# 71 instead of 72 blocks in each of two passes over a routed mixture

### What does this kernel compute?

```python
def _moe(tokens, router_w, w1, b1, w2, b2):      # TOP_K = 2, 8 experts
    logits = tokens @ router_w.T
    probs = softmax(logits)
    rw, re = top_k(probs, TOP_K)
    rw = rw / maximum(rw.sum(-1, keepdims=True), 1e-12)
    combine = zeros((N, E)).at[arange(N)[:, None], re].set(rw)
    out = tokens
    for e in range(E):
        h = gelu(tokens @ w1[e] + b1[e])
        y = h @ w2[e] + b2[e]
        out = out + combine[:, e:e + 1] * y
    return out

x = x + gnn(_layernorm(x), adj, ...)
x = x + _moe(_layernorm(x), ...)
```

### Which lines change?

A pass has 71 blocks: the largest number that 16384 tokens spread over 8 experts can fill, (16384 + 8 * 255) // 256. The number is no longer a multiple of eight, so seven ticks of each pass are written out, and eight loop passes of eight blocks follow. The loop's body starts at the tick's place modulo eight: 7 in pass one, 6 in pass two. The counts of the waits follow. In pass one the first block of each loop body waits for one more finished block before its rows are loaded.

```diff
 def two_passes(eng, count, depth, tick, step):
 
-    assert count % step == 0 and depth <= step
+    peel = (count - 1) % step + 1
+    assert depth <= peel
     for k in range(2):
-        for u in range(k * count, k * count + step):
+        first = k * count + peel
+        for u in range(k * count, first):
             tick(Group(eng, u), None)
-        with eng.Fori(k * count + step, (k + 1) * count - 1, step) as i:
+        at = first % step
+        with eng.Fori(first - at, (k + 1) * count - at - 1, step) as i:
             cache = {}
-            for u in range(step):
+            for u in range(at, at + step):
                 tick(Group(eng, u, i, cache), k)
     for u in range(2 * count, 2 * count + depth - 1):
         tick(Group(eng, u), None)
@@
-    NBLK = TOK // BLK + E
+    NBLK = (TOK + E * (BLK - 1)) // BLK
@@
-        assert NBLK == (E + 1) * NROW
+        assert NBLK == (E + 1) * NROW - 1
@@ sync, loads of a block's rows
                     if b.has(NROW):
-                        sp.wait_ge(y_ready, b.n(1 - NROW))
+
+                        early = b.reg is not None and k == 0 and b.off < NROW
+                        sp.wait_ge(y_ready, b.n((2 if early else 1) - NROW))
@@ sync, before the first load of partial sums
                         for i in range(NY):
-                            sp.wait_ge(y_scattered[i], 16 * TB * NBLK // NY)
+                            sp.wait_ge(y_scattered[i], 16 * TB * len(range(i, NBLK, NY)))
@@ gpsimd, at the end
             for i in range(NY):
-                pool.wait_ge(y_scattered[i], 16 * TB * 2 * NBLK // NY)
+                pool.wait_ge(y_scattered[i], 16 * TB * len(range(i, 2 * NBLK, NY)))
@@ vector, pass two
                     if part == 1:
-                        dve.wait_ge(partial_loaded[b.off % NROW], b.n(NROW - b.off % NROW - NBLK, 16 // NROW))
+                        first = NBLK + (b.off - NBLK) % NROW
+                        dve.wait_ge(partial_loaded[b.off % NROW], b.n(NROW - first, 16 // NROW))
```

### What does the profiler show before the change?

How to read it: one execution, slowest core, us unless ns; L and a number is a source line. 1 busy time by engine, 2 the same in 40 slices (tenths; PEclk the granted TensorE clock), 3 DMA queues, 4 the chain that set the end, 5 groups by cost and what they waited for, 6 DMA issues and landing times.

```text
span 1952.2 us, 46298 instructions
## 1 busy us (share of the span) xinstructions
PE 1823.1 (93%) x13636; PEld 1433.5 (73%) x13637; DVE 1678.3 (86%) x5393; ACT 1264.9 (65%) x3147; POOL 786.2 (40%) x665
## 2 busy tenths in 40 slices
PE   5689999999999999999999999999749999899996
PEld 3467777777777777777778777777537777787885
DVE  4677899999999999999999999888758888788886
ACT  1366666666667666676666766655438889766664
POOL 0011122333322433224333233334536666666765
PEclk9899999999999999999999999999869999999998
DMA  4000111122111121111211112112255555477784
GB/s 120 20 30 18 52 39 53 50 66 81 54 51 49 62 84 54 51 49 60 82 59 51 49 55 74 50 42 77 94 159 161 174 171 172 134 233 232 231 237 124
DMA packets 149801, 180.66 MB, mean 93 GB/s; under 512 B 21339, under 2 KB 132957, under 8 KB 149600
## 3 DMA queue, kind: packets, MB, share of 16 engines
q1 hardware_dynamic: 123616, 112.19, 21.3%
q0 software_dynamic: 26112, 67.55, 9.3%
HBM read 99.49 MB, written 84.38 MB: 94 GB/s over the span
## 4 chain that ended last, share of the span: by engine, by line
PE 87%; DVE 5%; issue 2%; ACT 2%; POOL 2%; DMA 1%; SPq 1%; DVEq 0%; POOLq 0%; ACTq 0%
PE D L1328 17%; PE D L1318 16%; PE D L1534 10%; PE D L1516 9%; PE D L1343 8%; PE D L1371 4%; PE D L1296 4%; PE D L1356 3%; PE D L1379 3%; PE D L1309 3%; PE D L1362 3%; PE D L1502 3%; PE D L1303 2%; PE D L1283 1%; POOL partial_sums L581 1%
## 5 line engine op out<-in xcount | busy, mean ns | idle before, releaser
L541 POOL TENSOR_TENSOR prob<-prob,rinv 128x1024 f32<-128x1024 f32 x64 | 124.9, 1951 | 727.1 <-DVE rinv L1112 531.9
L547 POOL DMA_INDIRECT choice_rows<-row_out,slot_now x256 | 254.2, 993 | 153.3 <-DVE row_out L1166 89.4
L603 ACT ACTIVATE prob<-prob,nmx 128x128 f32<-128x128 f32 x512 | 197.7, 391 | 84.7 <-DVE nmx L945 84.7
L1534 PE MATMUL D<-m_w,prob 128*128 x1728 | 222.3, 276 | 16.5 <-issue 13.2
L1318 PE MATMUL D<-w_f,hid 128*128 128x256 f32 x1024 | 226.2, 379 | 0.0
L1318 PEld LDWEIGHTS D<-w_f,hid 128*128 128x128 f32 x1024 | 194.9, 190 | 29.1
L1534 PEld LDWEIGHTS D<-m_w,prob 128*128 128x128 f16 x1728 | 157.0, 97 | 76.4 <-issue 48.9
L581 POOL DMA_INDIRECT partial_sums<-x,idx x144 | 163.8, 1138 | 99.9 <-DVE x L1251 60.5
L581 POOL DMA_INDIRECT out_dram<-x,idx x144 | 164.6, 1143 | 82.2 <-issue 43.1
L746 ACT ACTIVATE prob<-D,m_b 128x256 f16<-128x256 f32 x288 | 120.8, 470 | 90.1 <-PE D L1516 89.1
L1328 PE MATMUL D<-x2s,w_f 128*128 128x512 f16 x768 | 175.7, 379 | 0.0
(11 more groups left out here) (269 smaller groups left out, 4425.4 us busy)
## 6 DMA issues: line engine op xcount, KB each, us to landing
x_in<-in_x_dram SPq DMA_DIRECT2D x32, 512.0 KB, 5.6
x_res<-in_x_dram SPq DMA_DIRECT2D x32, 512.0 KB, 4.8
row_out<-choice_rows SPq DMA_DIRECT2D x36, 260.0 KB
row_out<-choice_rows SPq DMA_DIRECT2D x36, 258.0 KB
x<-choice_rows SPq DMA_DIRECT2D x18, 260.0 KB, 2.9
x<-choice_rows SPq DMA_DIRECT2D x18, 258.0 KB, 3.4
hb<-partial_sums SPq DMA_DIRECT2D x18, 256.0 KB
yb<-partial_sums SPq DMA_DIRECT2D x18, 256.0 KB
```

What stands on the lines that cost most here:

```text
L541: return pool.tensor_tensor(prob[:, jj], prob[:, jj], rinv[:, jj].unsqueeze(2).to_broadcast([P, 8, P]), ALU.mult)
L547: pool.indirect_dma_start(out=slots[k], in_=row_out[:, g.par(), j, FROM[k]:FROM[k] + WIDTH[k]], in_offset=None, out_offset=bass.IndirectOf ...
L603: last = act.activation(prob[:, jj, i], prob[:, jj, i], ACT.Exp, bias=nmx[:, jj, i:i + 1], scale=float(1 / np.sqrt(HD)), accum_out=rsum[:, ...
L1534: last = pe.matmul(D2[:, b.par() * 512 + j * D:b.par() * 512 + (j + 1) * D], hS[:, b.par(), p, c, j * P:(j + 1) * P], m_w[:, 1, a, ds(e * ...
```

### How fast was the old version?

| what | value |
|---|---|
| median of 3 runs | 1960.58 us |
| profiled execution | 1953.93 us, span 1952.2 us |
| TensorE busy over the span | 1823.1 us, 93% |
| VectorE busy | 1678.3 us, 86% |
| ScalarE busy | 1264.9 us, 65% |
| GpSimd busy | 786.2 us, 40% |
| first matmul of the mixture | 1443.9 us |
| last first-layer matmuls of the mixture | begin by 1934.3 us |

### What happened to the run time?

The kernel needs nearly the same time, 0.26% less.

| | before | after |
|---|---|---|
| median | 1958.71 us (8 runs) | 1953.2 us (8 runs) |
| profiled execution, its span | 1953.93 us, 1952.2 us | 1952.26 us, 1950.5 us |
| ratio of the times | | 0.9974, 95% interval 0.9963 to 0.9984 |
| TensorE's second-layer matmuls | 1728 | 1704 |

The ratio on 1958.7 us is 5.1 us less, with 3.1 to 7.2 us as its interval.

What follows compares the result with a forecast made beforehand. TensorE was taken to set the mixture stage's pace, with nothing idle to absorb a removed block. One block fewer per pass, about 6.7 us together, gave 1960.6 - 6.7 = 1953.9 us, range 1949.5 to 1958.5.

Steps and rivals of the forecast that it cites:

- The price of a block: Mixture stage on TensorE: one block fewer per pass gives back about 3.31 us and 3.4 to 3.5 us, together about 6.7 us.
- The pass boundary: Between the passes: TensorE's 4.63 us wait for the last scatter and first partial sums stays, counted as nothing.
- The later release of one row load: Pass one, once per loop pass: still leaves about six ticks of 3.4 us against loads of 2.9 to 3.4 us; not seen.
- the tail: End of the span, after the last blocks: forecast as unchanged.
- the shorter table: Table two columns shorter per operation on one partition: forecast to give a fraction of a microsecond.
- the case that had 0.33: Whole kernel: the outcome "within", a change inside the 0.3% bound, given chance 0.33.
- The prediction's own adverse case: Rotated loop bodies restart worse at each wrap: 0.6 us in each of 16 loop passes, 9.6 us, time 1963.5 us; slower 0.05.

### Why was the prediction right, and where its sum was off?

**The cause.** The kernel is 5.1 us faster (ratio 0.9974, interval 0.9963 to 0.9984) because each pass runs one blank block fewer on TensorE, the engine that paces the mixture: it is busy in 26 of every 27 us of the loops. The profile counts 1704 second-layer matmuls for 1728, two blocks of twelve; the scatter queue moves the same 67.55 MB as before, so the two blocks produced nothing. Two experiments show that the blocks are the cause. With 79 blocks per pass, the eight more written out and the loops left alone, the kernel took 2007.12 us, 55 us above the changed kernel, or 3.46 us for each of 16 blank blocks. And with all 72 blocks in the new layout (loop bodies that begin one or two ticks earlier, ticks written out behind them, and the later row load) it took 1959.96 us, 2.9 us more than before (1.0 to 5.1); against that kernel the two blocks fewer are worth 8.0 us (5.1 to 10.9).

**The price of a block.** The forecast took 3.31 us in pass one and 3.4 to 3.5 us in pass two from the starts of successive second-layer groups, 6.7 us together. The second figure rests on one interval of 3.53 us just behind the boundary; 56 blocks of that pass averaged 3.35 us. The added blocks gave 3.46 us each (3.2 to 3.7), 6.9 us for two: this term held. The shortest round in the trace after the change, 1711.18 to 1714.24 us, is 3.06 us, with no idle time noted: 1.31 us for each twelve matmuls and 0.44 us for the transposes. By the Trainium skill, "TensorE: Matmul & The Clock Gate", section "Wait — 56ns, not 53.3ns?", a matmul at the full clock takes its columns at 2.4 GHz and about 2.5 ns; for 256 columns that makes an estimate of 109 ns, 1.31 us for twelve. The trace agrees: 1712.49 less 1711.18 us is 1.31 us, at a granted clock of 1.00.

**What was counted as nothing.** The pass boundary kept its wait: TensorE stood 4.63 us before and 4.60 us after. The later release of one row load per loop pass of pass one, made alone in the kernel before, gave 0.9991 (0.9981 to 1.0001). From the last first-layer group to the end of the span there are 19.1 us before and 18.7 us after, so the tail is nearly as it was. The fraction of a microsecond forecast for the shorter table is not shown by any run: the mixture's first second-layer group starts anywhere from 1448.84 to 1453.87 us in the profiled executions.

**What was mis-sized.** The sum forecast 6.7 us, 0.34%; the runs show 5.1 us, 0.26%. The chances put 0.62 on a gain of more than 0.3%, and the measured middle lies on the other side of that bound, in the case that had 0.33. The interval reaches from 3.1 to 7.2 us and so excludes neither 6.7 us nor 0.3%, but the middle is 1.6 us short. The missing term is the new loop layout: the sum took the rate of the remaining blocks as unchanged, and the layout alone, with all 72 blocks, cost 2.9 us (1.0 to 5.1). Traces of single executions put the time into the loops. Seven loop passes of each pass, 112 blocks, took 378.33 us before, 380.07 us after, and 381.06 us with 72 blocks in the new layout. The 1.74 us between the first two must not be taken to the tenth, as the kernel before with only the later load took 377.44 us.

**How it costs is open.** The prediction's own adverse case was a restart of each loop pass that is 0.6 us worse. It is not that: the tick that crosses a restart averaged 3.90 and 3.74 us in the two passes before, 3.90 and 3.79 us after, 0.4 us in all 14 restarts together. Nor is a cost seen of the place of the bodies alone (with 71 blocks and seven loop passes, bodies in line, which begin at a multiple of eight as before, and turned bodies, which begin at 7 and 6 modulo eight as in the changed kernel, took 1948.36 and 1948.35 us), nor of the later load alone. A comparison over the same 96 blocks, from the thirteenth to the sixty-first second-layer group of each pass, with six restarts in each pass, does sort the kernels in two:

| kernel | pass one, us | pass two, us | together |
|---|---|---|---|
| before | 163.33 | 160.57 | 323.90 |
| before with the later load | 161.61 | 161.72 | 323.33 |
| 71 blocks, seven loop passes, in line | 162.89 | 161.45 | 324.34 |
| 71 blocks, seven loop passes, turned | 162.09 | 161.89 | 323.98 |
| the changed kernel | 163.18 | 161.75 | 324.93 |
| 72 blocks, new layout | 163.40 | 162.24 | 325.64 |
| 79 blocks, eight more written out | 163.27 | 162.59 | 325.86 |
| 79 blocks, ninth loop pass | 162.54 | 163.19 | 325.73 |

By their sums the last four average 1.65 us more than the first four, and every one of them is above every one of the first. They share turned bodies, the later load and eight or more loop passes. The later load stands in pass one only, while 1.03 of the 1.65 us are in pass two, so the load is a doubtful cause. Turned bodies with eight loop passes and without the later load were not tried, and each row is one execution.

**Why the time came out so near.** 1953.9 us was forecast and 1953.2 us measured, and that is in part luck, as two small errors met. The three runs known at the time had a median of 1960.58 us and all eight have 1958.71 us, 1.9 us lower, while the gain was smaller than forecast by about as much. The ratio is the better test of the sum than the time.

### What carries over to other kernels?

Where a loop's count was rounded up for convenience, price the surplus iteration on the pacing engine: a blank block cost 3.46 us here, a whole round of TensorE. When such a change also moves the seam between written-out and looped ticks, test the seam with the count left alone; here it cost 2.9 us (1.0 to 5.1), against 6.9 us for the two blocks. For a gain of a quarter of a per cent, do not compare two profiled spans: a stage that was not touched differed by 3.6 us between them.

### What did the runs show beyond the expectation?

A loop restart is visible and costs. In the windows of seven loop passes, the 14 ticks of the changed kernel that cross a restart average 3.85 us between second-layer groups and the 98 others 3.33 us, so a restart costs 0.52 us; in the kernel before it is 3.82 and 3.32 us, 0.50 us. The long tick moved with the loop body, from between the thirteenth and fourteenth group to between the twelfth and thirteenth of pass one, so it belongs to the restart and not to a block. The timeline of TensorE around one of them in pass two, 1738.13 to 1742.06 us, 3.93 us:

```profile
1738.13 1.53 PE L1540 MATMUL D<-m_w,prob 128*128 x12 [0.29 <-issue]
1739.49 0.60 PE L1508 MATMUL D<-ident,x 128*128 128x128 f32 x4
1740.13 1.53 PE L1522 MATMUL D<-x1s,m_w 128*128 128x256 f16 x12
1742.06 1.60 PE L1540 MATMUL D<-m_w,prob 128*128 x12 [0.40 <-issue]
```

The transposes start 1739.49 us and the first layer 0.64 us later, where it is 0.44 us in straight code, and 0.40 us of idle time put down to issue follow before the next second-layer group. The Trainium skill, "Advanced Engine Details and Errata", section "Control Flow Timing", has 51 ns for a branch that is always taken and 108 ns for one that compares; no run here shows a branch by itself, and the 0.52 us between the two kinds of tick is more than both together.

Seven loop passes instead of eight, with the ticks written out, took 1948.4 us, the fastest time seen, 9.6 to 10.2 us below before. Two blocks at 3.46 us and two restarts at 0.52 us explain 8.0 us of it, inside both intervals (6.7 to 12.5 and 7.2 to 12.9 us). So with seven loop passes the gain is what the blocks and the restarts are worth, with no loss seen in the loops.
